# Flamingo-style layer in fp32 on one core: a set-up that loads less, the qkv weights split inside the first block, and a second place for the last projection's operand

## The diff under test

- Set-up: the load and the split of the qkv weights, the load of `read1` and the second block of x leave it; the first block of x is issued at once.
- Read phase: once the first x is in, SyncE loads `read1` and the three raw weights into SQY and the places of ZH and ZL; then GpSimd loads the second block of x. ScalarE and VectorE split the weights, a third at a time, within the first block's read.
- The first block's steps have an order of their own on TensorE, ScalarE and VectorE, outside the loop.
- In the loop, `project(n - 1, 2)` is cut in two halves around `x_var(n + 1, 0)` and `(1)`, and some steps change places.
- The last block's s = 1 operand has a second place, `ZH_last` and `ZL_last`, over the first half of X.

```diff
 # setup_phase
-        loads = [..., (masks[:], io["masks"]), (t["read1"][:], io["read1"]),
+        loads = [..., (masks[:], io["masks"]),
                  (t["read1_gb"][:], io["read1_gb"])]
             @block.gpsimd
-                eng.wait_ge(w_loaded.sem, w_loaded.at())
-                for half in range(2):
-                    for c in range(C):
-                        eng.dma_start(*rows_of_x(t, io["x_c"], c, half))...
+                for c in range(C):
+                    eng.dma_start(*rows_of_x(t, io["x_c"], c, 0))...
             @block.sync
-                eng.dma_start(raw[:], io["qkv"]).then_inc(w_loaded.sem, w_loaded.unit)
             @block.vector
-                eng.tensor_tensor(t["qkv_l"][:], raw[:], t["qkv_h"][:].bitcast(F32), ALU.subtract)...
             @block.scalar
-                eng.activation(t["qkv_h"][:], raw[:], ACT.Copy)...
 # read_phase
-        ZH = sb("ZH", [P, HC, T], F32R)
+        ZH = [sb("ZH", [P, HC, T], F32R), nc.alloc_sbuf_tensor_at("ZH_last", [P, HC, T], F32R, offset=t["x_at"])]
+        RAW = [SQY[:]] + [nc.alloc_sbuf_tensor_at(f"w_raw{o}", [P, HC, T], F32, offset=z_at + (o - 1) * 4 * HC * T)[:] for o in (1, 2)]
+        def z_place(n, s):
+            return 1 if (n, s) == (NB - 1, 1) else 0
             @block.gpsimd
+                eng.wait_ge(w_in.sem, w_in.at(0, 4))
+                for c in range(C):
+                    eng.dma_start(*rows_of_x(t, io["x_c"], c, 1))...
             @block.sync
+                eng.wait_ge(x_in[0].sem, x_in[0].at(0, C))
+                eng.dma_start(t["read1"][:], io["read1"])...
+                for o in range(3):
+                    eng.dma_start(RAW[o], io["qkv"][:, o * HC * H:(o + 1) * HC * H]...)...
             @block.tensor
+                read(0, 0); read(0, 1); y_mean(0, 0); read(0, 2); y_mean_close(0, 0)
+                x_mean(1); y_mean(0, 1); y_var(0, 0); x_mean_close(1); ...
+                x_var(1, 0); x_var(1, 1); project(0, 0); x_var(1, 2); x_var(1, 3)
+                y_var(0, 2); x_var_close(1); y_var_close(0, 2)
+                for n in range(1, NB + 1):
 ...
-                    if new:
-                        x_var(n + 1, 0)
-                        x_var(n + 1, 1)
-                    if now:
-                        y_mean_close(n, 1)
-                    if old:
-                        project(n - 1, 2)
+                        y_mean_close(n, 1)
+                    project(n - 1, 2, 0, 2)
+                    if new:
+                        x_var(n + 1, 0)
+                        x_var(n + 1, 1)
+                    project(n - 1, 2, 2, TT)
             @block.scalar
+                def high(o):
+                    eng.wait_ge(w_in.sem, w_in.at(0, 4))
+                    eng.activation(weights("qkv_h", o), RAW[o], ACT.Copy)...
 # z_high
+                    if z_place(n, s):
+                        eng.wait_ge(xn_out[0].sem, xn_out[0].at(NB // 2 - 1, C))
+                        eng.wait_ge(rd.sem, rd.at(NB - 2, 3 * HC))
+                    else:
+                        past(eng, pj, n, (s - z_place(n, s - 1)) * TT)
+                high(0); take_y(0, 0); high(1); take_y(0, 1); y_mean_copy(0, 0); high(2); take_y(0, 2); ...
 # the loop, last turn only
+                        affine(n - 1, 1)
+                        if not now:
+                            z_high(n - 1, 1)
             @block.vector
+                def low(o):
+                    eng.wait_ge(w_high.sem, w_high.at(0, o + 1))
+                    eng.tensor_tensor(weights("qkv_l", o), RAW[o], weights("qkv_h", o).bitcast(F32), ALU.subtract)...
+                x_scale(0, 0..3); low(0); low(1); low(2); centre(0, 0); x_centre(1, 0); centre(0, 1); scale(0, 0)
+                x_centre(1, 1); centre(0, 2); z_low(0, 0); scale(0, 1); x_centre(1, 2); x_centre(1, 3)
```

More of the change, by code:

```diff
@@ L77, in ev @@
             return Count(ctx, nc, "s0_" + name, **k)
-        raw = ctx.enter_context(nc.sbuf_tensor("qkv_raw", [P, 3 * HC * H], F32))
         pos_i = ctx.enter_context(nc.sbuf_tensor("pos_i", [P, B * KT], I32))
@@ L89, in setup_phase @@
         loaded = ev("loaded", unit=16)
-        w_loaded = ev("w_loaded", unit=16)
-        high = ev("high")
         dve = ev("dve")
         act = ev("act")
-        low = ev("low")
         loads = [(pos_i[:], io["pos"]), (inv[:], io["inv_freq"]), (gates[:], io["gates"]),
-                 (idf[:], io["ident"]), (masks[:], io["masks"]), (t["read1"][:], io["read1"]),
+                 (idf[:], io["ident"]), (masks[:], io["masks"]),
                  (t["read1_gb"][:], io["read1_gb"])]
@@ L100, in _ @@
             def _(eng):
-                eng.wait_ge(w_loaded.sem, w_loaded.at())
-                for half in range(2):
-                    for c in range(C):
-                        eng.dma_start(*rows_of_x(t, io["x_c"], c, half)).then_inc(t["x_in"][half].sem, t["x_in"][half].unit)
+                for c in range(C):
+                    eng.dma_start(*rows_of_x(t, io["x_c"], c, 0)).then_inc(t["x_in"][0].sem, t["x_in"][0].unit)
             @block.sync
             def _(eng):
-                eng.dma_start(raw[:], io["qkv"]).then_inc(w_loaded.sem, w_loaded.unit)
                 for dst, src in loads:
@@ L174, in _ @@
                 eng.wait_ge(dve_order.sem, dve_order.next(0))
[L175 to L178, removed]
             @block.scalar
@@ L182, in _ @@
                 act_order = Chain(act)
-                eng.wait_ge(w_loaded.sem, w_loaded.at())
-                eng.activation(t["qkv_h"][:], raw[:], ACT.Copy).then_inc(high.sem, high.unit)
                 eng.wait_ge(dve.sem, dve.at(k=15))
@@ L216, in read_phase @@
         Y = sb("Y", [P, 3, HC, T])
-        ZH = sb("ZH", [P, HC, T], F32R)
-        ZL = sb("ZL", [P, HC, T], F32R)
+        z_at = (nc.sbuf_base + 31) // 32 * 32
+        ZH = [sb("ZH", [P, HC, T], F32R), nc.alloc_sbuf_tensor_at("ZH_last", [P, HC, T], F32R, offset=t["x_at"])]
+        ZL = [sb("ZL", [P, HC, T], F32R), nc.alloc_sbuf_tensor_at("ZL_last", [P, HC, T], F32R, offset=t["x_at"] + 4 * HC * T)]
         R = sb("R", [P, 4, T])
@@ L227, in read_phase, with weights @@
         x_in = t["x_in"]
+        w_in, w_high, w_low = ev("w_in", per=4, unit=16), ev("w_high", per=3), ev("w_low", per=3)
+        RAW = [SQY[:]] + [nc.alloc_sbuf_tensor_at(f"w_raw{o}", [P, HC, T], F32, offset=z_at + (o - 1) * 4 * HC * T)[:] for o in (1, 2)]
+        def weights(k, o):
+            return t[k][:, o * HC * H:(o + 1) * HC * H].rearrange("p (a n) -> p a n", a=HC)
+        def z_place(n, s):
+            return 1 if (n, s) == (NB - 1, 1) else 0
         xn_out = [ev(f"xn_out{a}", per=C, unit=16) for a in range(2)]
@@ L250, in _ @@
             def _(eng):
+                eng.wait_ge(w_in.sem, w_in.at(0, 4))
+                for c in range(C):
+                    eng.dma_start(*rows_of_x(t, io["x_c"], c, 1)).then_inc(x_in[1].sem, x_in[1].unit)
                 for n in range(2, NB):
@@ L267, in store @@
                                   OUT[:, tt].rearrange("p (h a d) -> p h a d", h=NH // 2, a=1)).then_inc(stored[tt].sem, stored[tt].unit)
+                eng.wait_ge(x_in[0].sem, x_in[0].at(0, C))
+                eng.dma_start(t["read1"][:], io["read1"]).then_inc(w_in.sem, w_in.unit)
+                for o in range(3):
+                    eng.dma_start(RAW[o], io["qkv"][:, o * HC * H:(o + 1) * HC * H].rearrange("p (a n) -> p a n", a=HC)).then_inc(w_in.sem, w_in.unit)
                 for n in range(NB + 1):
@@ L320, in read @@
                         past(eng, y_in, n, s * HC + hc - 1)
+                        if n + s + hc == 0:
+                            eng.wait_ge(w_in.sem, w_in.at(0, 4))
                         quarters(RD[hc % 2], lambda j: t["read1"][:, 4 * hc + j, OUTPUT[s]], X[:, n % 2, 4 * hc:4 * hc + 4], True, True
@@ L340, in y_var_close, with project @@
                     close(YV, 1 + OUTPUT[s], yv)
[L342 to L346, removed]
+                def project(n, s, first=0, last=TT):
+                    o, place = OUTPUT[s], z_place(n, s)
+                    if first == 0:
+                        eng.wait_ge(z.sem, z.at(n, 2 * s + Z_HIGH))
+                        eng.wait_ge(zl.sem, zl.at(n, s + 1))
+                        eng.wait_ge(w_high.sem, w_high.at(0, 3))
+                        eng.wait_ge(w_low.sem, w_low.at(0, 3))
+                    for tt in range(first, last):
                         k = s * TT + tt
@@ L357, in project @@
                             for zz, ww in ((ZH, "qkv_h"), (ZL, "qkv_h"), (ZH, "qkv_l")):
-                                mm = eng.matmul(ps[:, bank], zz[:, ic, tt * P:(tt + 1) * P], t[ww][:, bass.ts(o * HC + ic, H)],
+                                mm = eng.matmul(ps[:, bank], zz[place][:, ic, tt * P:(tt + 1) * P], t[ww][:, bass.ts(o * HC + ic, H)],
                                                 start=step == 0, stop=step == 3 * HC - 1)
@@ L367, in _ @@
                 x_var_close(0)
-                for n in range(NB + 1):
```

(144 more changed lines are left out.)

## The program it belongs to

```python
def rat_read(res, W, gamma, beta, num_outputs):       # num_outputs = 3: q, k, v
    x = res.reshape(b, l, H, C)                       # H = 512, C = 4; b, l = 2, 1024
    y = jnp.einsum('blhc,hoc->bloh', x, W)
    mu = y.mean(-1, keepdims=True)
    var = y.var(-1, keepdims=True)
    yn = (y - mu) * jax.lax.rsqrt(var + EPS)
    yn = yn * gamma.reshape(num_outputs, H) + beta.reshape(num_outputs, H)
    return yn.reshape(b, l, num_outputs * H)

def attention(qkv_in, qkv_w, pos):
    q, k, v = jnp.split(qkv_in, 3, axis=-1)
    q = jnp.einsum('bli,oi->blo', q, qkv_w[0]).reshape(b, l, NH, HD)
    ...
    q = rope(q, pos)
    k = rope(k, pos)
    ...

x = x + jnp.tanh(g_xattn[0]) * layer(_layernorm(x, axis=-1), pos_BxS, ...)
x = x + jnp.tanh(g_ffn[0]) * ffn(_layernorm(x, axis=-1), sign, scale)
```

## The kernel as it stood

| | before |
|---|---|
| median of 3 runs | 2368.22 us (2366.9 to 2369.29) |
| profiled execution | 2370.22 us, span 2368.3 us |
| PE busy | 2051.8 us, 87% of the span |
| DVE busy | 1409.7 us, 60% |
| ACT busy | 981.7 us, 41% |
| bytes moved | 452.91 MB, mean 191 GB/s |

### Profiler output for the unedited kernel

How to read it: one execution, slowest core, us unless ns; L and a number is a source line. 1 busy time by engine, 2 the same in 40 slices (tenths; PEclk the granted TensorE clock), 3 DMA queues, 4 the chain that set the end, 5 groups by cost and what they waited for, 6 DMA issues and landing times.

```text
span 2368.3 us, 25199 instructions
## 1 busy us (share of the span) xinstructions
PE 2051.8 (87%) x9650; PEld 1401.6 (59%) x9650; DVE 1409.7 (60%) x1546; ACT 981.7 (41%) x1371; POOL 409.8 (17%) x322
## 2 busy tenths in 40 slices
PE   0688986899999995457998999999999999999998
PEld 0144554555555552235876767766777667766786
DVE  2456865767677672585854763955747747657300
ACT  2466652477777775315326333025243034340200
POOL 0000001655555550000000000110001110011111
PEclk9799997799999997779999999999999999999999
DMA  9376453666656664242646655865856865668666
GB/s 212 71 156 140 104 122 122 213 226 220 214 207 216 223 213 166 89 164 80 253 179 237 240 205 184 239 194 229 294 201 173 267 211 207 244 209 253 156 178 140
DMA packets 180169, 452.91 MB, mean 191 GB/s; under 512 B 64086, under 2 KB 64342, under 8 KB 164942
## 3 DMA queue, kind: packets, MB, share of 16 engines
q1 hardware_dynamic: 145566, 311.67, 39.4%
q0 software_dynamic: 32752, 129.41, 19.2%
q10 hardware_dynamic: 1728, 10.18, 1.2%
HBM read 304.04 MB, written 147.16 MB: 191 GB/s over the span
## 4 chain that ended last, share of the span: by engine, by line
PE 48%; DVE 5%; DMA 4%; ACT 2%; issue 1%; POOL 0%; POOLq 0%; SPq 0%; DVEq 0%; ACTq 0%
PE ps L1608 17%; PE ps L1421 8%; PE ps L1422 8%; PE ps L1423 8%; PE ps L1440 3%; DMA sign_h<-sign_h_scratch 2%; PE ps L1479 1%; PE ps L1488 1%; DMA up<-up_s_scratch 1%; DVE Y L1911 1%; PE ps L1529 1%; ACT L1637 1%; PE ps L1517 1%; DMA wall_a<-wall_s_scratch 1%; ACT E_mlp L1660 0%
## 5 line engine op out<-in xcount | busy, mean ns | idle before, releaser
L1608 PE MATMUL ps<-XH,sign_h 128*128 128x512 f32 x768 | 313.0, 408 | 9.0 <-DMA sign_h<-sign_h_scratch 8.9
L1608 PE MATMUL ps<-XL,sign_h 128*128 128x512 f32 x768 | 300.2, 391 | 0.0
L995 DVE TENSOR_REDUCE maxes<-ps 128x1 f32<-128x512 f32 (+3 forms) x384 | 208.3, 555 | 116.7 <-PE ps L835 85.4
L1421 PE MATMUL ps<-ZH,up 128*128 128x512 f32 x512 | 219.2, 428 | 11.3 <-DVE ZL L1936 8.9
L1422 PE MATMUL ps<-ZL,up 128*128 128x512 f32 x512 | 202.3, 395 | 0.0
L1423 PE MATMUL ps<-ZH,up 128*128 128x512 f32 x512 | 202.1, 395 | 0.0
L928 ACT ACTIVATE probs<-ps 128x512 f32<-128x512 f32 (+3 forms) x384 | 167.5, 485 | 41.0 <-PE ps L860 26.9
L1608 PEld LDWEIGHTS ps<-XH,sign_h 128*128 128x128 f32 x768 | 144.8, 189 | 56.7 <-issue 14.6
L876 PE MATMUL ps<-probs,v_ones 128*64 128x512 f32 (+3 forms) x768 | 173.1, 530 | 0.0
L832 PE MATMUL ps<-turned_k,turned_q 96*128 96x512 f32 (+3 forms) x384 | 159.4, 428 | 12.0 <-DVE maxes L995 10.3
L1608 PEld LDWEIGHTS ps<-XL,sign_h 128*128 128x128 f32 x768 | 144.9, 189 | 34.9 <-issue 6.2
(11 more groups left out here) (296 smaller groups left out, 4238.5 us busy)
## 6 DMA issues: line engine op xcount, KB each, us to landing
sign_h<-sign_h_scratch SPq DMA_DIRECT2D x256, 256.0 KB, 3.7
up<-up_s_scratch SPq DMA_DIRECT2D x58, 1024.0 KB, 6.2
proj<-proj_s_scratch SPq DMA_DIRECT2D x58, 632.0 KB, 3.9
X<-in_x POOLq DMA_DIRECT2D x16, 1024.0 KB, 17.8
xn_scratch<-X SPq DMA_DIRECT2D x16, 1024.0 KB, 14.2
sign_raw<-in_sign SPq DMA_DIRECT2D x32, 512.0 KB, 7.7
sign_h_scratch<-sign_high SPq DMA_DIRECT2D x32, 512.0 KB, 3.5
sign_l_scratch<-sign_low SPq DMA_DIRECT2D x32, 512.0 KB, 4.9
```

Of the source, the lines that this page charges most:

```text
L995: eng.tensor_reduce(MAXES[:, e, q, k0 // T:k0 // T + 1], ps[:, MX[m % 2], 0:w], AX.X, ALU.max).then_inc(mx_read.sem, mx_read.unit)
L1421: eng.matmul(out_ap, lh, rh, start=start, stop=False, skip_group_check=True)
L1608: mm = eng.matmul(ps[:, sign_bank(m)], s[q][:, f], x[:, n], start=n + w == 0, stop=n == NF - 1 and w == len(operands) - 1, skip_group_chec ...
```

## On the chip

The kernel now needs 1.3% less time.

The changed kernel takes 2337.87 us (median of 4 runs, 2335.61 to 2340.86), the kernel before beside it 2367.56 us (2366.9 to 2369.29). The ratio is 0.9874, with a 95% interval of 0.986 to 0.9889: 1.3% faster, some 30 us. The profiled execution took 2339.19 us, its span is 2337.3 us. The forecast was 2326 us, in a range of 2313 to 2341 us.

What follows compares the result with a forecast made beforehand. The prediction saw TensorE idle until about 57 us, the set-up waiting for both halves of x. Gains of 31 + 2 + 7 + 2 = 42 us gave 2326 us, range 2313 to 2341 us.

Steps and rivals of the forecast that it cites:

- The set-up: Start of the kernel: holding only one half of x, it ends near 25 us; first matmul about 31 us earlier.
- The first block: Read phase, first scaling to first projection (52.3 us before): new order and weight splits, net put at 2 us gained.
- The last two projections: End of read phase: a second operand place brings high parts early; last projection starts about 7 us sooner.
- The third projection in two halves: Read-phase loop: splitting it around the next block's variance sums may give 2 us more.
- The strongest way to the other side: First block stretched, next x late: some 50 us lost against 40 gained, 2378 us; slower by over 0.2%: chance 0.04.

## Looking back

### Why the prediction was right in direction and 12 us too far

The kernel became faster because the set-up ends sooner and the end of the read phase has no gaps. The main cause is the set-up: the first matmul moved from 56.46 to 27.41 us. With the second half of x loaded in the set-up again it came at 47.66 us, and the span was 17.2 us longer. The forecast was a sum of 31 us for the set-up, 2 for the first block, 7 for the last projections and 2 for the split third projection, 42 in all; the spans differ by 31.0 us and the medians by 30 us. That the time, 2337.87 us, still lies in the forecast's range (2313 to 2341 us) owes something to luck: the set-up, the first block, the middle of the read phase and what follows it fell some 15 us short together, and the last projections gave some 4 us more than was forecast.

- **The set-up, 31 us: 29.05 us measured.** The mechanism was right. The forecast said that the tables would be done before x had come, since their loads no longer stood behind 3 MB of weights. They were last: x had come at about 24.5 us, but the last table load, 12 KB issued at 3.09 us, took 12.7 us to land while x was on its way, the tables began at 15.93 us and ended at 26.9 us. Behind the weights, in the kernel before, that load had taken 9.7 us. A load of 8 KB issued before x was moving took 1.7 us. Loads of 64 and 128 KB stood ahead of the 12 KB in its own queue; no run separates their share from that of x. The Trainium skill ("DMA: Bandwidth & Descriptors", section "Queues, rings and completion order") says that a DMA engine takes turns between its queues, packet by packet. The trace fits that as far as it goes: the 12 KB came later than the 8 KB had, but long before x was complete.
- **The first block, 2 us gained: 5.3 us lost.** This is the step that failed: "I expect the next block's read to start later against that projection than now, and put the net at 2 us gained." The sign of the delay was seen and its size was not worked out. TensorE takes its work in order, and the next block's first variance sums stood ahead of the first projection. The projection's operand was ready at 98.6 us; the sums waited for a centring that VectorE ends at 105.2 us, and TensorE stood idle for 10.47 us. The sums that follow the projection, and with them the next block's scaling, came later too. With half of the projection put ahead of those sums, it started at 98.67 us, and the second block's first projection came 6.7 us sooner, 30.4 us ahead of the kernel before. So the place of the sums alone is worth more than the whole loss. The splits of the weights, which the forecast named as the burden, count for less: with all of them ahead of the first scaling, where ScalarE and VectorE stand idle, the second block's first projection came 2.3 us sooner. What it cost to put all three reads ahead of the first mean sums was not tried by itself.
- **The last two projections, 7 us: 11.3 us measured.** The mechanism was right, the term too small: the forecast named the waits, without saying how they add up to 7, and not the clock behind them. Before, the two projections took 12.6 and 13.1 us at mean granted clocks of 0.87 and 0.83; without gaps they take 22.5 us together at 1.00. That is some 3 us, and the gaps are some 8. With the second place taken away again, and the high part back at its old turn, that stretch took 48.3 us instead of 36.1 us and the attention began 12.5 us later.
- **The third projection in two halves, 2 us: 1.5 us in the one stretch where it can be read.** From the second block's first projection to the third's the changed kernel is 1.46 us faster: the variance sums there had followed a wait of 3.00 us and taken 3.28 us, and now follow without one and take 1.92 us. No run took the split away alone, and some other steps changed place too, so this is a reading of the trace. The next stretch, which has no split, gave it back: 63.9 us instead of 62.3. Behind a wait of 2.18 us that both kernels have, the granted clock fell to 0.66 in the changed kernel and stayed at 1.00 before. The kernel with the second half of x in the set-up again, whose loop is the same, kept 1.00 and took 62.4 us. So that loss is not the loop's work, and why the clock falls there in some kernels stays open. The other split lies in the stretch that the first block's loss covers, where its share can't be told.
- **Behind the read phase, 0: about 3.3 us lost.** The attention began 34.3 us sooner, the span ended 31.0 us sooner, though the program behind that point is the same. From the attention's first load to the end it took 1967.9 us before and 1971.2 us after; in the four other kernels, with the same later phases, 1968.6, 1969.9, 1970.4 and 1972.0 us. So the changed kernel lies within what equal programs show, and the kernel before just below. Another half microsecond went between the last projection and the attention's first load. What makes the difference was not tried and stays open.

The strongest way to the other side, a first block stretched by some 50 us with the second x late, did not come: the second block's mean sums started at 75.75 us, straight behind their predecessors, without a wait for x.

### What to carry to other kernels

A phase that waits for all of its loads keeps every engine for as long as its slowest transfer: let it load only what its successor needs first, and look at what is last afterwards, because here the tables took that place from x. When the order of an in-order engine is written by hand, ask of each item what it waits for and what ready work stands behind it: the place of two small sums was worth 6.7 us, the place of all the splits that were moved into the same block 2.3 us. A gap ahead of matmuls can cost more than its length: behind gaps of 3.04 and 4.43 us the last two projections took 25.7 us together, without them 22.5 us.

### What the runs showed of the hardware that was not expected

- A 12 KB load took 12.7 us from issue to landing with 4 MB on another queue in flight and 192 KB ahead of it on its own, an 8 KB load issued 2.3 us before it 1.7 us.
- With one place for the operand, TensorE's granted clock was 0.50 (its lower level, 1.2 GHz) for the first 5 us of a projection that began after 3.04 us idle, and 0.52 for the 5 us around the start of one that began after 4.43 us idle; without those gaps it stayed at 1.00 (2.4 GHz) through both.
- Work that comes sooner can run slower. With the first block mended, the fourth block's 32 mean matmuls began after 3.19 us of waiting for x and took 6.52 us; 5.4 us later in the changed kernel, after 1.91 us of waiting, they took 3.64 us.
- The same short wait can cost clock or not. Behind a wait of 2.18 us at the same place of the program, the granted clock stayed at 1.00 in three of the six kernels and fell in the other three, to 0.66 or 0.67 over the 5 us that follow; the stretch around it took 62.3 to 62.4 us in the former and 63.9 to 64.0 us in the latter.
